# One attention layer and a routed feed-forward layer on eight cores: scores that run on across heads, and expert units of 256 rows that keep their weights

## What was changed

Attention: the score, exponential and product steps form one sequence over all heads, with three buffers of exponentials in place of two, products up to two steps behind the scores, and the drain of a head placed behind the next head's second score. The normalisation is split into two steps ("norm" on ScalarE, "nmul" on VectorE, a step later). The 16 maxima columns are transposed by one TensorE operation, copied once, and one DMA lays them out as a row of the query tile.

Experts: units have 256 rows, 23 of them in place of 15. The 32 weight chunks of an expert have 32 buffers of their own. Where a unit's expert is that of the unit before, the 32 indirect DMAs are issued with an index beyond the bound, and move nothing. The second product of a unit runs over all 4 PSUM banks of its output at once. The tile x2 no longer stays on chip: it goes to DRAM and comes back behind the last unit's first product. The final additions have 16 buffers in place of 8.

```diff
-UB = 512
+UB = 256
 UT = UB // 128
 NU = (2 * T - NE) // UB + NE
 NSL = NU * UT
-NRING = 12
+NCH = 32
...
-        out.extend(("mrow", dict(h=h, b4=b4)) for b4 in range(4))
+            gap = len(old) // 2
+            out.extend(new[:1])
+            out.extend(old[:gap])
+            out.extend(new[1:])
+            out.extend(old[gap:])
+        out.append(("mrow", dict(h=h)))
...
+    main = []
...
+    behind = []
+    ready = []
+    ev = 0
+    side, done, used = [], 0, 0
+    total = sum(f["hi"] - f["lo"] + 200 for f in main) // NH
+    for now in main:
+        if now["first"]:
+            put(side[used:])
+            side = beside(now["h"] + 1) if now["h"] + 1 < NH else []
+            done, used = 0, 0
+        steps.append(("score", now))
+        behind.append(now)
+        drain = len(behind) > 1 and behind[-2]["last"]
+        late = now["kc"] == 1 or (now["last"] and now["nb"] == len(main) - 1)
+        go = len(behind) - 1 if drain else (1 if len(behind) > 2 and not late else 0)
+        done += now["hi"] - now["lo"] + 200
+        n = min(len(side), len(side) * done * 100 // (92 * total))
+        mid = (used + n) // 2
+        put(side[used:mid])
+        for _ in range(go):
+            f = behind.pop(0)
+            steps.append(("av", f))
+            for bank in range(2):
+                u0 = f["half"] * 1024 + bank * 512
+                if f["kc"] == (u0 + 384) // 128:
+                    steps.append(("norm", dict(h=f["h"], half=f["half"], u0=bank * 512, ev=ev)))
+                    ready.append((now["nb"] + 1, dict(steps[-1][1])))
+                    ev += 1
+        put(side[mid:n])
+        used = n
+        while ready and ready[0][0] <= now["nb"]:
+            steps.append(("nmul", ready.pop(0)[1]))
+    for f in behind:
+        steps.append(("av", f))
+        if f["last"]:
+            steps.append(("norm", dict(h=f["h"], half=1, u0=512, ev=ev)))
+            ready.append((0, dict(steps[-1][1])))
+    for _, f in ready:
+        steps.append(("nmul", f))
...
-                    h, b4, ci = f["h"], f["b4"], f["ci"]
+                    h, ci = f["h"], f["ci"]
                     pa_is_free(e, ci)
-                    if b4 == 0:
-                        e.wait_ge(*v_pa.at(("m", h)))
-                    for k4 in range(4):
-                        col = (h % 2) * NQT + b4 * 4 + k4
-                        ins = mm(PA[ci % 2][0:1, k4 * 128:(k4 + 1) * 128],
-                                 m_all[:, col:col + 1], ident[:], True, True)
-                    ins.then_inc(*t_pa.up(ci))
+                    e.wait_ge(*v_pa.at(("m", h)))
+                    o = (h % 2) * NQT
+                    e.transpose(PA[ci % 2].bitcast(BF16)[0:NQT, 0:128], m_all[:, o:o + NQT],
+                                ident[:]).then_inc(*t_pa.up(ci))
...
-                        e.wait_ge(*a_pa.at(("mrow", h)))
+                        e.wait_ge(*s_mr.at(h))
...
+            def unit_transpose(u, q):
+
+                if q == 0:
                     e.wait_ge(*s_xg.at(u))
                     if u >= 1:
                         e.wait_ge(*a_xt.at((u - 1, 7)))
                 else:
+                    e.wait_ge(*a_xt.at((u, 3)))
                 tp = BANK[7].bitcast(BF16)
+                for g in range(4):
+                    for t in range(UT):
+                        o = t * D + (4 * q + g) * 128
+                        ins = e.transpose(tp[:, g * UB + t * 128:g * UB + t * 128 + 128],
+                                          xg[:, o:o + 128], ident[:])
+                ins.then_inc(*t_xt.up((u, q)))
+
+            unit_transpose(0, 0)
+            unit_transpose(0, 1)
             for u in range(NU):
                 e.wait_ge(*a_xt.at((u, 7)))
                 for c in range(16):
+                    e.wait_ge(*s_wch[c].at(u))
                     for f in range(2):
                         ff = 2 * c + f
                         if ff >= 3:
                             e.wait_ge(*a_gelu.at((u, ff - 3)))
+                        elif u >= 1:
+                            e.wait_ge(*a_gelu.at((u - 1, NFC - 3 + ff)))
                         for dc in range(ND):
+                            ins = mm(BANK[4 + ff % 3][:, 0:UB],
+                                     wch[c][:, (f * 8 + dc) * 128:(f * 8 + dc + 1) * 128],
                                      xgT[u % 2][:, dc * UB:(dc + 1) * UB], dc == 0, dc == ND - 1)
                         ins.then_inc(*t_f1.up((u, ff)))
+                for kt in range(NFC):
+                    c = 16 + kt // 2
+                    if kt % 2 == 0:
+                        e.wait_ge(*s_wch[c].at(u))
+                    if kt == 0 or kt >= NFC - 3:
+                        e.wait_ge(*a_gelu.at((u, 28 if kt == 0 else kt)))
+                    if kt in (4, 18) and u + 1 < NU:
+                        unit_transpose(u + 1, kt // 18)
+                    for t in range(UT):
+                        for half in range(2):
+                            if kt == 0 and u >= 1:
+                                e.wait_ge(*v_ps.at((u - 1, t, half)))
+                            w0 = (kt % 2) * 1024 + half * 512
+                            ins = mm(BANK[2 * t + half],
+                                     a_sb[:, kt * UB + t * 128:kt * UB + t * 128 + 128],
+                                     wch[c][:, w0:w0 + 512], kt == 0, kt == NFC - 1)
                             if kt == NFC - 1:
+                                ins.then_inc(*t_y.up((u, t, half)))
+                    if kt % 2 == 1 and kt != NFC - 1:
+                        ins.then_inc(*t_w.up((u, c)))
 
...
+            step(e.tensor_tensor(ux_f[:, 2 * NU + 1:3 * NU], ux_f[:, 1:NU], ux_f[:, 0:NU - 1],
+                                 ALU.is_equal))
+            step(e.tensor_copy(idx_c[:], ux_f[:, NU:2 * NU]))
+            step(e.scalar_tensor_tensor(ux_f[:, NU + 1:2 * NU], ux_f[:, 2 * NU + 1:3 * NU],
+                                        float(2 * NE * 128), ux_f[:, NU + 1:2 * NU], ALU.mult,
+                                        ALU.add))
+            step(e.tensor_copy(idx_c[:, 1:NU], ux_f[:, NU + 1:2 * NU]), "idx")
...
-                    e.wait_ge(*t_xt.at((u - 1, 7)))
+                    e.wait_ge(*t_xt.at((u - 1, 1)))
                 if u >= 2:
                     e.wait_ge(*a_gelu.at((u - 2, NFC - 1)))
                     e.wait_ge(*a_xt.at((u - 2, 7)))
-                    e.wait_ge(*v_y.at((u - 2, 1, 3)))
+                    e.wait_ge(*v_y.at((u - 2, 1, 1)))
...
+            for i in range(3):
+                e.wait_ge(*s_x2[i].at(NQT - 1 - (NQT - 1 - i) % 3))
             for u in range(NU):
+                unit_first = u == 0
+                if not unit_first:
+                    unit_gather(u)
+                for c in range(NCH):
+                    if u >= 1:
+                        chunk_is_used(u - 1, c)
+                    if unit_first and c == 4:
+                        unit_gather(0)
+                    e.indirect_dma_start(wch[c][:], None, w1[c] if c < 16 else w2[c - 16],
+                                         bass.IndirectOffsetOnAxis(ap=idx_c[:, u:u + 1], axis=0),
+                                         bounds_check=r_tab, oob_is_err=False).then_inc(*s_wch[c].up(u, 16))
...
+            for h in range(NH):
+                e.wait_ge(*a_pa.at(MROW_CI[h]))
+                e.dma_start(qm_of(h)[64:65, :].rearrange("o (t c) -> o t c", c=128),
+                            mt[h % 2][:]).then_inc(*s_mr.up(h, 16))
...
+                if u == NU - 2:
+                    for i in range(3):
+                        e.wait_ge(*s_x2[i].at(NQT - 1 - (NQT - 1 - i) % 3))
+                    e.wait_ge(*t_f1.at((NU - 1, NFC - 1)))
+                    for i in range(NQT):
+                        e.dma_start(xo[i][:], x2_d[i * 128:(i + 1) * 128]).then_inc(
+                            *s_xo[i // 4].up("all", 16))
```

More of the change, by code:

```diff
@@ L126, in attention_steps @@
                 cells = [(max(a, lo), b) for a, b in chunks(org, h1, 512)]
[L127 to L142, removed]
+                main.append(dict(h=h, half=half, kc=kc, org=org, lo=lo, hi=h1, cells=cells,
+                                 diag=(c0 >= h0), nb=len(main), first=(kc == 0 and half == 0),
+                                 last=(kc == h1 // 128 - 1)))
@@ L150 @@
 QK_CI = {(f["p"], f["qk"], f["q4"]): f["ci"] for kind, f in STEPS if kind == "qkv"}
+MROW_CI = {f["h"]: f["ci"] for kind, f in STEPS if kind == "mrow"}
 LAST_CI = max(PA_BY)
@@ L208, in build_nc @@
         af = at("af", (128, T), F32, 72 * kb)
+        pt2 = at("pt2", (128, 1024), BF16, 188 * kb)
+        mt = [at("mt%d" % i, (NQT, 128), BF16, 190 * kb + 512 * i) for i in range(2)]
         arena = at("arena", (128, 57344), BF16, 80 * kb)
@@ L229, in build_nc @@
         junk = at("junk", (128, D), BF16, 62 * kb)
-        x2 = at("x2", (128, NQT * D), F32, 112 * kb)
+        x2 = [at("x2_%d" % i, (128, D), F32, (112 + 4 * i) * kb) for i in range(3)]
```

(78 more changed lines are left out.)

127 lines of the change are left out of this document (39 added, 88 removed).

## The program it belongs to

```python
# per core: x (2048 tokens, 1024 features), float32
h = layernorm(x) * (1 + ca) + sa
x = x + ga * attention(h)            # 16 heads of 64, causal, softmax, W_qkv, W_o
h = layernorm(x) * (1 + cb) + sb
logits = h @ Wg                      # 8 experts; top 2 of each token, gates by softmax
for e in range(8):
    a = gelu(layernorm(h) @ fc1_w[e] + fc1_b[e])     # 1024 -> 4096
    y = a @ fc2_w[e] + fc2_b[e]                      # 4096 -> 1024
    out += y * comb[:, e]
x = x + gb * out
```

## Where the time went without the edit

| | before |
|---|---|
| runs, us | 3056.45, 3088.03, 3384.0 (median 3088.03) |
| the profiled execution, us | 3069.47 |
| its span on the slowest core (core 3), us | 3067.7 |
| spans of the eight cores, us | 2986.5 to 3067.7 |
| PE busy | 2538.9 us (83%) |
| DVE, ACT, POOL busy | 892.3, 1015.3, 710.7 us |
| chain that ended last | PE 70%, DVE 10%, issue 7%, ACT 6%, DMA 3% |

### Its profile

The page is one execution under the profiler, slowest core; times in us unless marked ns, Lnnn a source line. Parts: engine busy times, 40 slices in busy tenths (PEclk is TensorE's granted clock), DMA queues, the critical chain, the costliest instruction groups (busy, mean ns, idle before and its releaser), DMA issues.

```text
span 3067.7 us, 36265 instructions; the slowest of 8 cores (2986.5 to 3067.7 us)
## 1 busy us (share of the span) xinstructions
PE 2538.9 (83%) x12386; PEld 1152.2 (38%) x12386; DVE 892.3 (29%) x1557; ACT 1015.3 (33%) x1488; POOL 710.7 (23%) x702
## 2 busy tenths in 40 slices
PE   1677777777777761899999999999999999999991
PEld 0232333333333330344444444444444444444440
DVE  3745555564556484010010010100100100100105
ACT  1524555555555551311311312212222213123110
POOL 3022000000000002323323323323323333233314
PEclk7797999899999895899999999999999999999996
DMA  9430000000000132999999999999999999999966
GB/s 182 104 55 8 8 1 7 8 8 8 1 8 1 49 107 50 154 177 177 175 162 164 171 152 170 154 162 175 161 159 176 158 163 171 159 163 169 176 116 233
DMA packets 104782, 352.79 MB, mean 115 GB/s; under 512 B 13232, under 2 KB 13856, under 8 KB 103072
## 3 DMA queue, kind: packets, MB, share of 16 engines
q0 software_dynamic: 86032, 305.17, 60.3%
q1 hardware_dynamic: 18576, 45.31, 4.4%
HBM read 594.89 MB, written 28.31 MB: 203 GB/s over the span
## 4 chain that ended last, share of the span: by engine, by line
PE 70%; DVE 10%; issue 7%; ACT 6%; DMA 3%; another core or an unknown queue 2%; POOL 1%; DVEq 0%; ACTq 0%; SPq 0%; POOLq 0%
PE psBig L398 44%; PE psB L398 16%; PE psC L398 9%; DVE m_part L729 5%; ACT af L1016 1%; DMA wm<-wmodG 1%; PE psC L574 1%; ACT mu_b L1007 1%; ACT arena L991 1%; DMA x_in<-x_tok 1%; POOL yy L1210 1%; ACT arena L990 1%; DMA xr<-x_tok 1%; ACT a_sb L1071 1%
## 5 line engine op out<-in xcount | busy, mean ns | idle before, releaser
L1197 POOL DMA_INDIRECT ring<-w,idx_w x480 | 491.8, 1025 | 1147.9 <-PE psBig L398 620.4
L398 PE MATMUL psBig<-ring,a_sb 128*128 128x512 bf16 x2208 | 609.7, 379 | 0.1
L398 PE MATMUL psBig<-xgT,ring 128*128 128x512 bf16 x2304 | 528.9, 387 | 30.3 <-ACT a_sb L1071 20.7
L729 DVE TENSOR_REDUCE m_part<-psBig 128x1 bf16<-128x512 f32 (+3 forms) x640 | 373.6, 611 | 221.0 <-PE psBig L398 212.5
L398 PEld LDWEIGHTS psBig<-xgT,ring 128*128 128x128 bf16 x2304 | 228.3, 99 | 316.8 <-issue 57.1
L398 PE MATMUL psB<-ring,a_sb 128*128 128x512 bf16 x1088 | 344.1, 379 | 0.0
L1071 ACT ACTIVATE a_sb<-psBig,stab 128x512 bf16<-128x512 f32 x288 | 196.9, 687 | 414.0 <-PE psBig L398 348.2
L921 DVE TENSOR_TENSOR yt<-psBig,bias 128x512 f32<-128x512 f32 x69 | 47.7, 692 | 980.6 <-PE psBig L398 708.8
L398 PE MATMUL psBig<-arena 128*128 128x512 bf16 (+3 forms) x640 | 230.6, 366 | 100.8 <-DVE m_part L729 50.7
L1061 ACT ACTIVATE xgT<-psC,stab 128x512 bf16<-128x512 bf16 x120 | 93.3, 778 | 658.9 <-PE psC L574 652.0
L398 PEld LDWEIGHTS psBig<-ring,a_sb 128*128 128x128 bf16 x2208 | 214.1, 98 | 245.8 <-issue 2.6
(11 more groups left out here) (194 smaller groups left out, 2342.4 us busy)
## 6 DMA issues: line engine op xcount, KB each, us to landing
y_d<-y_sb SPq DMA_DIRECT2D x60, 256.0 KB
wm<-wmodG POOLq DMA_DIRECT2D x12, 1024.0 KB, 24.0
xr<-x_tok SPq DMA_DIRECT2D x16, 512.0 KB, 10.7
x_in<-x_tok SPq DMA_DIRECT2D x16, 512.0 KB, 3.9
out<-x SPq DMA_DIRECT2D x16, 512.0 KB
ring<-w,idx_w POOLq DMA_INDIRECT x480
arena<-wqkT POOLq DMA_DIRECT2D x16, 256.0 KB, 4.5
xn_d<-xn SPq DMA_DIRECT2D x16, 256.0 KB, 2.1
```

The costliest lines, as they stand in the source:

```text
L398: return e.matmul(out, lhsT, rhs, start=start, stop=stop, skip_group_check=True)
L729: e.reduce_max(m_part[:, col:col + 1], PA[ci % 2][:, 0:n], axis=AX).then_inc(*v_pa.up(ci))
L1197: e.indirect_dma_start(ring[n % NRING][:], None, src, bass.IndirectOffsetOnAxis(ap=idx_w[:, u:u + 1], axis=0), bounds_check=r_tab).then_in ...
```

## On the chip

The edit saved 7.9% of the run time.

| | before | after |
|---|---|---|
| median of the runs taken beside each other, us | 3217.68 (3056.45 to 3384.0, 4 runs) | 2837.19 (2818.28 to 2963.93, 4 runs) |
| ratio | | 0.9207, 95% interval 0.9099 to 0.9315 |
| profiled execution, us | 3069.47 | 2833.05 |
| span of the slowest core, us | 3067.7 (core 3) | 2831.5 (core 7) |
| PE busy | 2538.9 us (83%) | 2142.2 us (76%) |

The account below looks back on a forecast made before the run. The prediction took TensorE to bound the expert units. From 3070 us it subtracted 210 for experts, 90 for attention and 20 for the end, and added 10 for storing x2: 2760 us, range 2650 to 2880.

Parts of the forecast that it names:

- the wait for Gelu: Expert units: TensorE's wait for Gelu tiles, 38.7 us in 12 waits before, was to return at 3.2 us in each unit.
- TensorE bounds the units: Expert units: with half the columns, 54 us of matmuls, 2 for transposes, 1 to 2 for shorter matmuls; about 60 with waits.
- the changes of expert: Expert units: next rows, gathered behind 32 chunks, land 110 us after the last unit began, wanted at 96; 120 us over 7.
- a milder risk: Expert units: matmuls of 256 columns held back by their weight loads, or longer stalls at expert changes, cost up to 100 us.
- The first unit waits some 30 us for its own weights: Start of the expert stage: the first unit was to wait some 30 us until its own weights arrive.
- Expert stage 1540 us: All expert units: 23 units make 1390 us, plus 120 for expert changes and some 30 at first; 210 less than before.
- Attention 90 us less: Attention: waits for maxima and their copies, their matmuls, some reduction wait and head drains leave; 5.5 us a head, 90 in all.
- Storing x2 costs 10 us in the projection: Output projection: storing x2 was said to add perhaps 10 us.
- The end 20 us shorter: End of the kernel: 85 us before, perhaps 65 with x preloaded and all gathers issued at once.
- Transfers beyond the bound might hold the queue as real ones do: Weight queue, strongest counter-case: 23 units of 97 us take 2230 us, the kernel 3430; any slower outcome was given 0.02.

## Afterwards

### Why the prediction was too low by 77 us

The prediction said 2760 us; the kernel took 2837.19. It forecast 310 us less than the 3070 of the profiled execution before, and the profiled execution after had 236 us less on the slowest core. The direction held. Of the 74 us between these two differences the expert units account for 79 and the end for 24, while attention gave 26 more than forecast; the rest are small.

**The main cause of what was measured.** The step that failed is the wait for Gelu, put at 3.2 us in each unit as if it belonged to the kernel: on the slowest core it was 10.6, because the issue of indirect DMAs, priced at nothing, delays TensorE's signals there. The gain has two parts: attention, 835.0 to 719.2 us, and the expert units, 1780.2 to 1648.8 us on the slowest core, because 23 units of 256 rows are 23% fewer columns than 15 of 512. Most of what the smaller units could give did not arrive: with no weight DMA issued behind the first unit the same stage took 1357.0 to 1386.1 us. The missing part is lost in two ways, one on each die of the chip, and the kernel pays the worse one. On one die signals from TensorE to ScalarE arrive late, by 8 and 11 us in one unit near the end, while GpSimd issues indirect DMAs back to back: in all 10.6 us of waits in each unit on core 7. On the other die TensorE waits some 24 to 33 us at each change of expert for a gather that stands behind the new weights. That the issues do it is shown on one die of one chip: with the weight DMAs behind the first unit left out it took 2559.8 us, with all of them issued but moving nothing 2770.4. With the gather moved ahead of the weights the second loss vanished (one die 2554.6 us) and the kernel still took 2756.65 us, since the first stayed (2740.4 us on the other). With the weights also moved by 8 DMAs in a unit in place of 32, both dies were at 2580 us and the kernel took 2612.46.

Step by step:

- *TensorE bounds the units, and a unit costs half the columns: 54 us and some 3 more for transposes and short matmuls.* Right. On the undisturbed stretch of core 0 one unit follows another in 56.5 us; matmuls of 256 columns follow each other every 0.109 us, so their weight loads hold nothing back.
- *The wait for Gelu, 3.2 us, returns in each unit.* This is the term that failed most. It was read as a property of the kernel, a fixed cost once a unit. It depends on the core: in the same execution before, core 0 had 0.3 us of such waits in all, and TensorE busy 999.53 of 1000 us, where core 3 had 43. A second core would have shown it. After the change it is zero on core 0 and 10.6 us on core 7, where a unit of half the length issues nearly as many indirect DMAs, 36, as a unit of full length did (38), and more of them back to back. 23 times 7.4 us more is 170 us against the forecast. The waits also let the clock fall (eight matmuls of 256 columns took 1.87 us after one in place of 1.03), so that a unit took about 70.5 us on core 7, 14 more than an undisturbed one of core 0. The 120 us that the forecast had for the changes of expert mostly did not come on that core.
- *At a change of expert the next gather lands 110 us after the last old unit began, and is wanted at 96: 15 to 18 us.* The mechanism was right and showed on core 0; the wait was twice as long. The gather was wanted at 88 us, as units there are 56.5 us long and not 60, and landed at 124, since a unit's first weight DMA is issued only 12.5 us after it begins, behind its predecessor's last additions and four gathers. The wait is 36 us there, 233 us in seven changes (168 to 232 on the other three cores of the die). So longer stalls at the changes, which the forecast named as a milder risk, are real on that die. On core 7 the late signals stretch the units so far that the gather is in time: 1.5 us of waits. The two losses do not add, which is why the total missed by no more.
- *The first unit waits some 30 us for its own weights.* For its weights it waited 4 us on core 0. The long waits were for rows: 13 us for its own, and 44 within the first unit for those of the second, which were gathered behind all 32 chunks.
- *Expert stage 1540 us, 210 less than 1750.* It was 1648.8, 131 less than 1780.2, on the slowest cores; on core 0 88 less (1697.5 to 1609.2). The stage before was thus put 30 us too low, which hides part of the miss.
- *Attention 90 us less.* It was 116 to 117. The waits for the maxima's copies left, as said, 31.7 to 1.7 us over twelve heads, and the reductions' fell by 11, but those for the maxima themselves, which were to leave too, only fell from 13.3 to 8.9. More of the gain is in TensorE's busy time, 636 to 576 us over the stage at a mean granted clock of 0.92 and then 0.96; its idle time fell from 195 to 141. How much the products running two steps behind gave isn't known, as no run did the attention part alone.
- *Storing x2 costs 10 us in the projection.* The projection took 13 us longer; that the store is why wasn't tested.
- *The end 20 us shorter.* It wasn't: 69.1 us before, 70.2 after on core 0. Preloading x and issuing all gathers at once took away no time: GpSimd still issues 32 indirect DMAs one after another, 39.4 us busy of 70, while 8.4 MB come in and 8.4 MB go out. Which of the two sets the end wasn't tested.
- *Transfers beyond the bound might hold the queue as real ones do.* They do not: with all of them beyond the bound, one die took 2561.8 us. They cost through their issue, which the forecast had priced at nothing. (The 3430 us of that case should be 3450 by the forecast's own terms: 2760 with 2230 us of units in place of 1540.)

What stays open: why the issue of indirect DMAs delays signals, and why on one die of each chip only. The traces speak for closeness, and not number alone. On core 3 the kernel before issued 38 in a unit of about 118 us and lost 3 us, and 50 of its 51 late signals followed the one burst of eight or nine issues; on core 7 the kernel after issued 36 in some 70 us and lost 10.6. No run kept the number and changed the spacing. Nor did any run part the issue from the completion: every indirect DMA leaves 16 small packets that tell of its end, whatever it moves. The traces themselves hold a hint: on cores 4 to 7 of the kernel after they have 16.0 to 19.8 thousand semaphore updates, on cores 0 to 3, which ran the same program, 23.2 to 23.5 thousand, and nearly all that is missing are updates of DMAs. So records are lost exactly where signals are late, and whether the recording has a part in the delay isn't known.

### What to carry to other kernels

Read the waits on more than the slowest core before a wait is taken into a sum: a wait that another core of the same run does not have is not a fixed cost of the code, and may grow with something the change touches. A transfer that moves nothing still has to be issued; if units become smaller, merge their DMAs so that the number issued per unit of time doesn't double. And place a small gather that is needed soon ahead of a bulk load on the same queue, with one more buffer if that is what it takes.

### What the runs showed of the hardware

- 32 indirect DMAs of GpSimd per unit cost one die about 210 us over 22 units whatever they move. It took 2770.4 us where the 32 moved nothing (128 rows beyond the bound), 2764.8 with 16 such rows, 2760.7 with 128 rows of 8 bytes; the other die took 2561.8 in the first and 2545.1 in the last. With none behind the first unit, the die of the first figure took 2559.8 on the same chip.
- Which die it is differed between chips (cores 0 to 3 on one, 4 to 7 on another), and on a chip it stayed the same from run to run: six of six for the kernel with the early gather. In the two profiled executions compared at the start it is cores 1 to 3 before and cores 4 to 7 after.
- GpSimd needs about 1.3 us for each indirect DMA of 128 rows issued back to back, whether 0.5 MB move or nothing (0.99 us busy and 0.3 between); with 16 rows it was 0.90 us busy.
- Late signals follow issues that are close together: in the kernel before, on core 3, of 402 Gelus with at most five indirect DMAs issued in the 12 us ahead of them one started more than 1 us after its matmuls, and of 78 with six or more 50 did.
- An idle TensorE pays twice: after the 36 us wait on core 0 the granted clock was 0.5, the level of 1.2 GHz, and eight transposes took 1.01 us that took 0.61 in the same unit later.
